# A Mamba scan block: the Silu of the gate issued after the eight exponentials of its block instead of before them

**Trace summary.** The page is one execution under the profiler, slowest core; times in us unless marked ns, Lnnn a source line. Parts: engine busy times, 40 slices in busy tenths (PEclk is TensorE's granted clock), DMA queues, the critical chain, the costliest instruction groups (busy, mean ns, idle before and its releaser), DMA issues.

```text
span 9977.2 us, 59792 instructions; the slowest of 8 cores (9951.0 to 9977.2 us)
## 1 busy us (share of the span) xinstructions
PE 4426.6 (44%) x12160; PEld 1364.8 (14%) x12160; DVE 4800.3 (48%) x8041; ACT 3167.1 (32%) x4457; POOL 171.8 (2%) x221
## 2 busy tenths in 40 slices
PE   3645555546555789973232232322223232223335
PEld 1211111111111233320000000000000000000112
DVE  2343343343433322225655657566565657666444
ACT  2333332333232111122433334253333425343321
POOL 0000000000000000000000000000000000000000
PEclk8866666667667896665555555555555555555555
DMA  1124462100001241100000000000000000000010
GB/s 43 16 25 43 56 69 24 17 4 0 4 0 9 93 144 51 51 0 8 3 12 9 11 10 7 15 4 12 8 11 10 8 14 4 13 6 12 22 13 34
DMA packets 203016, 223.08 MB, mean 22 GB/s; under 512 B 131441, under 2 KB 140049, under 8 KB 200561
## 3 DMA queue, kind: packets, MB, share of 16 engines
q0 software_dynamic: 141104, 76.50, 7.2%
q1 hardware_dynamic: 61570, 142.76, 4.5%
HBM read 278.07 MB, written 65.03 MB: 34 GB/s over the span
## 4 chain that ended last, share of the span: by engine, by line
DVE 37%; PE 32%; issue 13%; ACT 13%; DMA 3%; DVEq 1%; POOL 0%; ACTq 0%; SPq 0%; POOLq 0%
DVE HBF L1709 13%; PE P2U L200 8%; PE PSU L200 5%; PE P3U L200 4%; DVE DBXP L1705 4%; PE PSU L848 3%; PE PSU L857 3%; DVE SROW L817 2%; ACT L1644 2%; DVE XCC L1434 1%; DVE SCBW L876 1%; DVEq L35 1%; PE P3U L1761 1%; DVE CARRY L1714 1%; ACT DAP L1644 1%
## 5 line engine op out<-in xcount | busy, mean ns | idle before, releaser
L1681 PE MATMUL P3U<-DBXP,EYEB 128*128 128x512 bf16 x1024 | 598.6, 585 | 2391.0 <-DVE DBXP L1716 2391.0
L1709 DVE TENSOR_TENSOR_SCAN HBF<-DAP,CARRY,DBXP 128x512 bf16<-128x512 bf16 x1024 | 1314.0, 1283 | 109.6 <-DVE DBXP L1705 4.1
L1705 DVE TENSOR_TENSOR DBXP<-U_CH,BREP 128x512 bf16<-128x512 bf16 x1024 | 428.6, 419 | 741.5 <-ACT DAP L1644 739.7
L876 DVE CAST SCBW<-PSU 128x512 bf16<-128x512 f32 x512 | 354.0, 691 | 769.2 <-PE PSU L848 765.1
L857 PE MATMUL PSU<-SCBW,HV 128*64 128x512 bf16 x960 | 461.2, 480 | 154.6 <-DVE SCBW L876 117.3
L848 PE MATMUL PSU<-QCB,RCB 128*128 128x512 bf16 x1024 | 473.8, 472 | 66.5 <-DVE ATTO L894 53.4
L1681 PEld LDWEIGHTS P3U<-DBXP,EYEB 128*128 128x128 bf16 x1024 | 107.2, 105 | 2886.8 <-issue 2886.8
L886 ACT CAST SCBW<-PSU 128x512 bf16<-128x512 f32 x512 | 300.1, 586 | 565.6 <-PE PSU L848 563.0
L200 PE MATMUL P2U<-YLN,W1E 128*128 128x256 bf16 x1024 | 465.3, 630 | 19.1 <-DMA W2E<-wfsc 19.1
L1656 ACT ACTIVATE DAP<-DT_CH,ACOL 128x512 bf16<-128x512 bf16 x512 | 359.0, 719 | 303.8 <-DVE HBF L1709 299.7
L1716 DVE TENSOR_TENSOR DBXP<-HBF,CREP 128x512 bf16<-128x512 bf16 x1024 | 425.0, 415 | 1.4 <-issue 1.4
(11 more groups left out here) (324 smaller groups left out, 7452.1 us busy)
## 6 DMA issues: line engine op xcount, KB each, us to landing
wfsc<-L_ffn_w POOLq DMA_DIRECT2D x16, 2048.0 KB, 90.0
SW1H<-wfsc SPq DMA_DIRECT2D x64, 256.0 KB, 2.7
SW3H<-wfsc SPq DMA_DIRECT2D x64, 256.0 KB, 3.0
SW2C<-wfsc SPq DMA_DIRECT2D x32, 512.0 KB, 3.4
W1E<-wfsc SPq DMA_DIRECT2D x8, 2048.0 KB, 8.6
W2E<-wfsc SPq DMA_DIRECT2D x8, 2048.0 KB, 13.1
WINS<-wmsc SPq DMA_DIRECT2D x64, 256.0 KB, 2.6
WINZ<-wmsc SPq DMA_DIRECT2D x64, 256.0 KB, 2.6
```

Of the source, the lines that this page charges most:

```text
L876: b.sV.inc(v.tensor_copy(SCBW[kt % 2][:], PSU[kt % 2][:, :]))
L1681: b.sT.inc(t.matmul(ybank[:, :], EYEB[:], DBXP[ni % 2][:], start=(ni == 0), stop=(ni == 7)))
L1705: b.sV.inc(v.tensor_mul(DBXP[ni % 2][:], U_CH[:, dt * QC:(dt + 1) * QC], BREP[:, ni * QC:(ni + 1) * QC]))
L1709: b.sV.inc(v.tensor_tensor_scan(HBF[ni % 2][:], DAP[ni % 4][:], DBXP[ni % 2][:], CARRY[:, dt * 16 + n: dt * 16 + n + 1], ALU.mult, ALU.add))
```

**Starting point.**

- time, median of 3 runs (range): 9984.25 us (9982.82 to 9990.81)
- profiled execution: own time / span of its slowest core: 9978.72 us / 9977.2 us
- spans of the eight cores: 9951.0 to 9977.2 us
- busy: PE / VectorE / ScalarE: 4426.6 us (44%) / 4800.3 us (48%) / 3167.1 us (32%)
- chain that ended last: DVE 37%, PE 32%, issue 13%, ACT 13%, DMA 3%
- of it, costliest line: DVE HBF L1709 (the scan), 13%

**Task.**

```python
xz = h @ Win
x, z = jnp.split(xz, 2, axis=-1)
...                                  # causal convolution, silu
dt = jax.nn.softplus(dbc[..., :DT_RANK] @ Wdt + bdt)
A = -jnp.exp(Alog)
dA = jnp.exp(dt[..., None] * A)      # 16 states per feature
dBx = dt[..., None] * Bm[:, :, None, :] * x[..., None]
def step(hc, ins):
    dA_t, dBx_t, C_t = ins
    hc = dA_t * hc + dBx_t
    y = jnp.einsum('bdn,bn->bd', hc, C_t)
    return (hc, y)
...
y = (y + Dp * x) * jax.nn.silu(z)
return y @ Wout
```

**Modification.** In the second pass the Silu of z moves in ScalarE's queue from ahead of the eight exponentials of its block to behind them. Since it no longer stands ahead of them, the count by which VectorE awaits each exponential is lower by one (`soff`). The operations, their waits and the queues of the other engines stay as they are.

```diff
-                            soff = 1 if npass == 1 else 0
+                            soff = 0
...
-                            if npass == 1:
-                                def _zsl(s, dt=dt, vb_cap=vb_cap):
-                                    b.sT.wait(s, zt_m[dt])
-                                    if dt >= 2:
-                                        b.sV.wait(s, gate3_m[dt - 2])
-                                    else:
-                                        b.sV.wait(s, vb_cap)
-                                    b.sS.inc(s.activation(ZT[dt % 2][:],
-                                                          PSU[2 + dt % 2][:, :], AF.Silu))
-                                    zsl_m[dt] = b.sS.n
-                                b.s(_zsl)
 
                             def _da03(s, npass=npass, dt=dt, vb_cap=vb_cap):
...
                             b.s(_da47)
+                            if npass == 1:
+                                def _zsl(s, dt=dt, vb_cap=vb_cap):
+                                    b.sT.wait(s, zt_m[dt])
+                                    if dt >= 2:
+                                        b.sV.wait(s, gate3_m[dt - 2])
+                                    else:
+                                        b.sV.wait(s, vb_cap)
+                                    b.sS.inc(s.activation(ZT[dt % 2][:],
+                                                          PSU[2 + dt % 2][:, :], AF.Silu))
+                                    zsl_m[dt] = b.sS.n
+                                b.s(_zsl)
```

**Predicted.** VectorE sets the pace within second-pass blocks but idles at seams. Waits of 70.8 us a pass shrink by about 54.6 us, 437 us over eight passes: 9984 - 437 = 9547 us, about 9555 us with a little given back; range 9515 to 9620 us.

**Effect.** The edit saved 4.3% of the run time.

The kernel after takes 9560.57 us (median; 9540.75 to 9604.71) against 9983.53 us for the kernel before in the same comparison: a ratio of 0.957, 95% interval 0.9546 to 0.9593, or 423 us less. The prediction was 9555 us, with a range of 9515 to 9620 us.

The account below looks back on a forecast made before the run.

Parts of the forecast that it names:

- queue effect: Seams between second-pass blocks: exponentials need neither z nor the gate, and are late only behind the Silu in ScalarE's queue; 437 us.
- Idle time that can go: VectorE's waits at the block starts of a second pass: 70.8 us in 8 blocks, over eight such passes.
- What stays in the first block of a pass: First block of a second pass: its 6.89 us wait shrinks to perhaps 1.5 us, its exponential still following B's last copies.
- What stays in the other blocks: Other seven blocks of a pass: waits shrink from 63.9 us to 7 x 2.1 = 14.7 us, for the Wout matmuls.
- The give-back: Third product of a block meets the sums now queued behind z: a little lost, about 9555 instead of 9547 us.
- The Silu now last in its block might have held up the gate: Strongest opposite case: exponentials still late, Silu delays the gate 64 times 1.9 us, about 10105 us; slower had chance 0.02.
- cannot move: Seam end: the wait for the Wout matmuls was claimed fixed, 2.1 us as at the end of a chunk.

**Why the prediction was right.**

The prediction said that VectorE's idle stretch at each seam between blocks of the second pass, some 9 us, was a queue effect: the exponentials need neither the gate nor z, but stood in ScalarE's queue behind a Silu that needed z, and z is made behind the gate of the block before. With the Silu behind them only the wait for the Wout matmuls would be left, and 437 us would go. That is the cause, and nearly its size: VectorE's waits ahead of the first product of a block (its first operation there, which awaits the first exponential and the Wout matmuls of the block before) fell by 431 us (739.7 us, all for exponentials, to 188.1 us for exponentials and 120.2 us for the Wout matmuls), the span fell by 429.7 us, and the median by 423 us.

Shown by experiment: with the Silu put back ahead of the exponentials but reading a tensor that is ready long before, the kernel took 9607.31 us and kept nine tenths of the gain (ratio to the kernel before 0.9607, against 0.957 for the change itself), although ScalarE had the same table loads and a Silu at the same place. So the loads and the Silu cost at the seam only because they began late. With the Silu behind the first exponential alone (9852.22 us, ratio 0.985), the wait moved to the second product (4.5 us a block) and about a third of the gain was left: the Mamba stage was 299 us longer than after the change. With it behind the third (9569.14 us, ratio 0.9566), all of the gain was there. A block needs the head start that covers z, the Silu, its loads and one exponential, about 7.2 us from its first product, and not more.

The seam before splits by its timeline: 8.72 us from the end of the gate to the first product, 4.63 us of it until z is done and the Silu's load starts, 4.09 us for load, Silu, load and the exponential. Neither part is needed at that place; 2.2 us, the Wout matmuls alone, remain. The rows of the trace before behind this, and the scan that frees the first exponential's buffer:

```profile
5113.36 1.28 DVE L1709 TENSOR_TENSOR_SCAN HBF<-DAP,CARRY,DBXP 128x512 bf16<-128x512 bf16 x1
...
5131.26 0.60 ACT L1629 ACTIVATE ZT<-P3U 128x512 bf16<-128x512 f32 x1
...
5131.88 1.28 ACT L1644 ACT_TABLE_LOAD   x1
5133.17 2.56 ACT L1644 ACTIVATE DAP<-DT_CH,ACOL 128x512 bf16<-128x512 bf16 x4
```

The scan ends at 5114.64. By its own waits in the program the exponential that starts at 5133.17 could have started then, over 15 us before the Silu's load at 5129.97.

Term by term:

- Idle time that can go. The prediction multiplied one pass's 70.8 us by eight passes, 566 us. All eight second passes hold 739.7 us less the 180.9 us of the first passes (in the trace after, 188.1 less 8 x 0.9), which is 559 us: 7 us too much.
- What stays in the first block of a pass: 1.5 us were guessed, 0.9 us was measured, 5 us less in eight blocks. The exponentials there follow the last copy of B; they don't wait for the last copy of C (in the trace after their table load starts at 5009.32, and that copy ends at 5010.60).
- What stays in the other blocks: 2.1 us was read from the same wait at the end of a chunk; 120.2 / 56 = 2.15 us was measured, 3 us more in 56 blocks. With these three terms the waits fell by 431 us where the sum had 437 us.
- The give-back, the reason for naming 9555 and not 9547 us: the third product was to meet sums queued behind z. This did not happen. In the Mamba stage of the trace after, the products that the exponentials gate wait only for ScalarE and for the Wout matmuls, never for a sum; at the seam looked at, the first sum ended at 5038.79 and the third product began at 5040.20 without idle time, a margin of 1.4 us. So it is partly luck that 9555 us came closer to the median of 9560.57 us than 9547 us would have: the 8 us stood for something that isn't there. The profiled execution after took 9549.09 us, and the runs lie between 9540.75 and 9604.71 us.
- The Silu now last in its block might have held up the gate. It was done 7.9 us before the gate's first operation started and 9.6 us before the gate's last product read it.

The words that the wait for the Wout matmuls "cannot move" say more than is known. It is there because the gate writes its product into the buffer that the first product of the next block overwrites. Another buffer for the gate would take that reason away; this was not tried. The margin of 1.4 us is smaller than the 2.2 us that could go, so by these two numbers the first sum, which stands behind the z matmuls, might then be met after all.

On table loads: here a load took 1.28 us, and the next operation followed 1.29 us after the load's start (the load at 5129.97, the Silu at 5131.26 in the trace before; the load behind the Silu, at 5131.88, starts 0.02 us after it ends). The Trainium skill (ScalarE: Activation LUTs, What ACT_TABLE_LOAD costs) states about 1283 ns for the load, which agrees, and a drain of about 1380 ns besides, which these rows don't show; the measurement decides. On the queue: in the trace before, ScalarE was idle for 16.82 us ahead of the Silu's load while the next exponential, whose buffer had been free for over 15 us of them, stood behind it. The Trainium skill (PSUM — Partial Sum Buffer, Engine vs sequencer instructions) calls ScalarE's queue strict FIFO: operations go in the order in which they were queued. The trace agrees.

**What to carry to other kernels.**

When an engine idles until the result of another that was idle itself, look at what stands at the head of that other engine's queue and what it waits for; work behind it that needs none of this can be put ahead, with no operation removed. Price such a change by what will end the wait next (here 2.2 us of 9), not by the whole wait. An operation that waits may stay fairly early in the queue, if the work ahead of it keeps the consumer busy until the operation is done and the next work has come out: three exponentials ahead of the Silu were enough here, one was not, and two were not tried.

**What was not expected of the hardware.**

Nothing that bears on the result. ScalarE reloaded the table for the last four exponentials of a block although the first four had used the same function just before (a load of 1.28 us at 5105.15 in the trace before, 64 times in the second pass). In the runs with the Silu behind the first or the third exponential there was a further such load in each block, ahead of the first exponential (192 loads for the first four exponentials instead of 128). What makes the load come again is not shown. These loads ended well before VectorE needed the exponential behind them (the one behind the load at 5105.15 is done at 5107.16, and the product that awaits it starts at 5112.84) and were not on the path here.
